# Two levels of scaling and two pair sums placed ahead of the feed-forward part's second mix, on VectorE

### What does this kernel compute?

```python
def _forward(x, state, ...):
    xa = _ln(x, ln1_w, ln1_b)
    sx = concat([state[:, 1:2], xa[:, :-1]], 1) - xa
    m = einsum('blfd,fdc->blfc', tanh((xa + sx*maa_x) @ maa_w1).reshape(B, L, 5, -1), maa_w2)
    xw, xk, xv, xr, xg = (xa + sx*(maa_j + m_j) for j in range(5))
    w = exp(-exp(time_decay + tanh(xw @ decay_w1) @ decay_w2))
    r, k, v, g = xr @ Wr.T, xk @ Wk.T, xv @ Wv.T, silu(xg @ Wg.T)
    # per head of 16 channels, per step of time:
    #   a = k v^T ; out = r (u*a + s) ; s = a + w*s
    y = groupnorm(out) * gn_w + gn_b
    x = x + y * g @ Wo.T
    xc = _ln(x, ln2_w, ln2_b)
    sxc = concat([state[:, 0:1], xc[:, :-1]], 1) - xc
    rr = sigmoid((xc + sxc*fmaa_r) @ fWr.T)          # the second mix
    kk = square(relu((xc + sxc*fmaa_k) @ fWk.T))     # the first mix
    return x + rr * (kk @ fWv.T)
```

### Which lines change?

VectorE's scaling of levels 0 and 1 and its use of pairs 0 and 1 come ahead of the second mix; the use of pair 2 stays behind it. No instruction is added or taken away, and no other engine's program changes.

```diff
                 if nxt and ln != l:
                     start_history()
                 if nxt:
+                    scale_level(m, 0)
+                    scale_level(m, 1)
+                    first_pairs(m, ln, 0, 2)
                     dve.wait_ge(s["v_ready"], m + 1)
                 toward(XC, MX[1], l, V_FR, s["fr_in"])
                 if nxt:
-                    scale_level(m, 0)
-                    first_pairs(m, ln, 0, 1)
-                    scale_level(m, 1)
-                    first_pairs(m, ln, 1, 3)
-                if nxt:
+                    first_pairs(m, ln, 2, 3)
                     scale_level(m, 2)
                     first_pairs(m, ln, 3, 4)
                     scale_level(m, 3)
```

### What does the profiler show before the change?

One profiled execution on the slowest core, in us unless ns is written; L12 is line 12 of the kernel. 1 busy time (PEld: TensorE's weight loads), 2 busy tenths in 40 slices (PEclk: granted clock), 3 DMA queues, 4 the chain that ended last, 5 costly groups with the idle time before them and its releaser, 6 DMA issues.

```text
span 917.2 us, 15416 instructions
## 1 busy us (share of the span) xinstructions
PE 876.7 (96%) x6016; PEld 618.7 (67%) x6016; DVE 683.6 (75%) x1170; ACT 313.5 (34%) x507; POOL 282.2 (31%) x195
## 2 busy tenths in 40 slices
PE   6997999999999999999999999999999999999888
PEld 4674787558775687748876487756877478755754
DVE  4439867987688866978579876988679885798462
ACT  2143233431434314441235324243144423343032
POOL 0445122722235122622127311352225322272000
PEclk9799999999999999999799999999999999999899
DMA  9400000000000004200010300000000000000000
GB/s 342 176 1 1 2 1 0 1 1 0 0 0 0 1 1 138 92 1 2 0 46 22 117 3 1 0 1 24 0 0 0 0 24 2 0 1 24 1 1 23
DMA packets 5076, 24.13 MB, mean 26 GB/s; under 512 B 608, under 2 KB 1248, under 8 KB 2848
## 3 DMA queue, kind: packets, MB, share of 16 engines
q1 hardware_dynamic: 5024, 23.41, 6.9%
HBM read 21.31 MB, written 2.10 MB: 26 GB/s over the span
## 4 chain that ended last, share of the span: by engine, by line
PE 77%; DVE 8%; issue 3%; ACT 1%; POOL 0%; DVEq 0%; ACTq 0%; POOLq 0%
PE PT L566 13%; PE PO L575 7%; PE EX L700 6%; PE EX L688 6%; PE PO L715 6%; PE PO L566 6%; PE PM L575 6%; PE PO L584 5%; PE PM L624 4%; PE PT L665 4%; PE PM L566 4%; PE PO L827 2%; PE EX L638 2%; DVE XC L1003 1%; PE PM L608 1%
## 5 line engine op out<-in xcount | busy, mean ns | idle before, releaser
L274 POOL TENSOR_TENSOR MX<-MX,XA 128x1024 f32<-128x1024 f32 x32 | 72.4, 2273 | 264.3 <-DVE MX L1023 139.4
L306 POOL TENSOR_TENSOR PR<-RB,KB 128x512 f32<-128x512 f32 x80 | 95.7, 1208 | 53.8 <-DVE KB L1044 25.6
L1073 DVE TENSOR_TENSOR RB<-RB,WT 128x512 f32<-128x512 f32 x56 | 55.9, 998 | 24.4 <-ACT KB L420 16.2
L688 PE MATMUL EX<-PR,CONST 64*64 64x512 f32 (+1 forms) x352 | 58.3, 585 | 10.6 <-issue 6.4
L566 PE MATMUL PT<-MX,Wg 128*128 128x256 f32 x256 | 60.9, 386 | 0.1
L566 PE MATMUL PT<-MX,Wk 128*128 128x256 f32 x256 | 59.8, 393 | 0.0
L566 PE MATMUL PT<-XC,Wv 128*128 128x256 f32 x256 | 58.6, 381 | 0.0
L419 ACT ACTIVATE RB<-RB 128x512 f32<-128x512 f32 x56 | 36.2, 646 | 63.4 <-DVE KB L1044 35.0
L1233 DVE TENSOR_TENSOR ST<-EX,CONST 128x512 f32<-128x512 f32 x64 | 41.9, 686 | 21.1 <-PE EX L700 20.1
L575 PE MATMUL PO<-Wo,XM 128*128 128x512 f32 x128 | 57.1, 599 | 0.0
L566 PEld LDWEIGHTS PT<-MX,Wk 128*128 128x128 f32 x256 | 49.4, 196 | 10.1 <-issue 3.3
(11 more groups left out here) (189 smaller groups left out, 1825.4 us busy)
## 6 DMA issues: line engine op xcount, KB each, us to landing
Wk<-squares SPq DMA_DIRECT2D x2, 1024.0 KB, 7.2
Wv<-squares SPq DMA_DIRECT2D x2, 1024.0 KB, 7.0
Wr<-squares SPq DMA_DIRECT2D x2, 1024.0 KB, 8.0
Wg<-squares SPq DMA_DIRECT2D x2, 1024.0 KB, 9.0
Wo<-squares SPq DMA_DIRECT2D x2, 1024.0 KB, 11.6
Wfk<-squares SPq DMA_DIRECT2D x2, 1024.0 KB, 12.5
Wfr<-squares SPq DMA_DIRECT2D x2, 1024.0 KB, 13.7
Wfv<-squares SPq DMA_DIRECT2D x2, 1024.0 KB, 14.6
```

The costliest lines, as they stand in the source:

```text
L274: nc.gpsimd.tensor_tensor(mx[:, :, :, :], mx[:, :, :, :], XA[:, :, :, 1:T + 1], ALU.add).then_inc(s["mixed"], 1)
L306: nc.gpsimd.tensor_tensor(o[:, :].rearrange("p (k t s) -> p k t s", t=h, s=h), r.unsqueeze(3).broadcast_to(shape), k.unsqueeze(2).broadcas ...
L688: last = nc.tensor.matmul(EX[h][to:to + 64, j * BT:j * BT + wide], heads, PR[BUFFER[PAIRS[p][h]]][rows, lo_col:lo_col + wide], start=True, ...
L1073: last = nc.vector.tensor_tensor(halves(RB[(i + 1) % 4][:, :], h)[1], halves(RB[i % 4][:, :], h)[1], wl.unsqueeze(2).broadcast_to([P, nk, ...
```

### What were the times without the change?

| | us |
|---|---|
| median of 3 runs | 918.45 (912.27, 918.45, 933.22) |
| the profiled execution's own time | 919.05 |
| its span | 917.2, granted clock 0.976 |
| TensorE (PE) busy | 876.7 (96%) |
| VectorE (DVE) busy | 683.6 (75%) |
| ScalarE (ACT) busy | 313.5 (34%) |
| GpSimd (POOL) busy | 282.2 (31%) |
| chain that ended last | PE 77%, DVE 8%, issue 3% |

### What was expected?

TensorE, busy 96% of the span, was taken to bound the kernel. Closing its waits would win at most 4.9 us (6.3 by the waits), some might come back, net gain 4.5 us: 914.0 us, between 909 and 920.

### Faster or slower?

Change in run time: +0.98%.

The kernel became slower: the ratio of the time after to the time before is 1.0098 (95% interval 1.007 to 1.0126), a loss of about 1%. The medians of 20 runs each are 925.87 us after and 920.74 us before, only 5.1 us apart. The profiled execution of the changed kernel took 935.65 us (span 933.9, mean granted clock 0.967), which is above its median; its total is therefore not compared with the 917.2 us of before, only its stretches at full clock are.

A forecast was written before the change was run, and what follows sets the result against it.

The forecast's parts named there:

- wasted time on VectorE's uses of pairs 0 and 1: Pair sums on TensorE: gaps ahead of pairs 1 and 2 close, winning at most 4.9 us, or 6.3 us by the waits.
- VectorE would stand ready when pair 0's sums came: VectorE finishes scaling levels 0 and 1 by about 375.3, when pair 0's sums arrive, and uses pair 0 until about 376.6.
- the mix at 2 to 3 us, with nearly no new wait: Second mix, between uses of pairs 1 and 2: takes 2 to 3 us, with nearly no new TensorE wait ahead of pair 3.
- My counter-case: GpSimd's earlier products slow VectorE's mix and scaling over 3.7 us; pairs 3 and 4 wait over 1 us each; 927 us.
- the forecast's own bound: Ahead of pair 3: with the mix at 3.7 us, a new TensorE wait of at worst 0.7 us per tile.
- the 0.7 us won: Gaps ahead of pairs 1 and 2, 0.22 and 0.48 us, close; TensorE runs 0.7 us ahead in each of seven tiles.

### Why was the prediction wrong?

I forecast 914.0 us, a gain of about 0.5% on the 918.45 us of before. The kernel took 925.87 us and is slower by 1.0% (ratio 1.0098, 1.007 to 1.0126). The kernel before took 920.74 us in the larger set of runs, so 2.3 us of the 11.9 us by which I missed lie in the starting value; the rest is the mechanism.

**The main cause.** The second mix of the feed-forward part now stands between VectorE's use of pair 1 and of pair 2, beside GpSimd's level-2 products, and takes 4.07 us there. TensorE may start pair 3 only when pair 2 has been used, and waits 0.92 to 1.09 us for it in every tile, and 0.33 to 0.65 us again ahead of pair 5. Two runs show it. With the use of pair 2 also moved ahead of the mix, and nothing else, the mix took 1.67 us, these gaps were gone but for one of 0.3 us, and at a mean clock of 0.967 the span was 922.5 to 923.4 us in place of 933.9. With the mix left in its place and GpSimd's level-2 products cut to an eighth (part of the computation is left out), it took 1.67 us as well, the gaps were gone, and the ratio to the kernel before fell from 1.0098 to 1.0023 (0.9986 to 1.006); the kernel before with the same cut has 1.0017 (0.998 to 1.0053). So it takes both: the place ahead of a use for which TensorE waits, and the products beside it.

**What was right.** The kernel before wasted time on VectorE's uses of pairs 0 and 1, and the change removed those waits: about 1.05 us in a tile at full clock. That VectorE would stand ready when pair 0's sums came was right too; it waited 1.02 us for them.

**The step that failed: the mix at 2 to 3 us, with nearly no new wait.** I took the mix between the uses of pairs 1 and 2 at 2 to 3 us, though a row of the kernel before had it at 3.72 us beside GpSimd's products, and I took the new wait of TensorE ahead of pair 3 at nearly nothing, at worst 0.7 us. The mix took 4.07 us, and the wait was 0.92 to 1.09 us. My 2 to 3 us lay between that row and the 1.7 us of a mix left alone, and nothing showed that the products would disturb it less in its new place. The mix reads two tensors from SBUF, as do the products. The Trainium skill, "SBUF — State Buffer", section "Who interferes with whom", says that a VectorE instruction with two SBUF inputs contends with a GpSimd instruction that reads SBUF; its section "Summary: rules for kernel authors" adds that the second one to issue waits until the first finishes. The traces agree: one of the mix's four instructions takes 0.48 us alone and 1.26 us (median) in the changed kernel, about the length of one of GpSimd's products (1.3 us), while VectorE's multiply with one input in PSUM stays at 0.68 us beside such products.

**What I left out: VectorE's idle time.** Before, the mix was nearly as slow (3.72 us), but it lay where VectorE would else have waited for much of that time: in the tile read, r was copied 0.5 us after the mix began, and pair 0 was summed 1 us after it ended. After the change VectorE is idle 3.4 us in that place (0.45 for r, 0.66 for ScalarE's copy, 1.02 and 1.25 for the sums of pairs 0 and 1), and the mix comes whole on top, in a stretch where TensorE waits for each use of a pair. I took the mix as work that could be put off to a place with slack; it was filling a hole. This is read from the traces, and no run tests it by itself. The idle time alone did no harm: with the use of pair 2 also ahead of the mix VectorE was idle 3.1 us in that place, and TensorE's pair sums waited less than before (4.5 us in place of 7.1).

**The waits I did not foresee.** The scaling of level 1 now runs beside GpSimd's first two products, which went from 2.81 to 3.42 us, and pair 0 waits for them: 4.2 us in seven tiles against 0.8. The forecast had no term for this. With the scaling of level 1 put behind the use of pair 0 this wait was all but gone, yet the ratio rose to 1.0155 (1.0072 to 1.0238), as the mix came later still (gap ahead of pair 3: 1.78 us); so it is a part of the loss, not its main cause. Ahead of pair 5 TensorE waits for VectorE's use of pair 4. GpSimd starts the level-3 products only when VectorE has scaled level 2, which stands behind the mix (GpSimd idled 5.26 us for it, 1.96 us before); so late, they run beside VectorE's scaling of level 3, whose second multiply takes 1.55 us in place of 0.68, and the use of pair 4 stands behind that. The slower multiply alone is not enough: with the use of pair 2 also ahead of the mix it took 1.55 us as well, but VectorE was earlier, and the gap stood in one tile of seven (0.3 us).

**The sum.** By the named waits the pair sums lose 15.2 us in place of 7.1, 8.1 us more in seven tiles. Whole tiles at full clock are 1.22 and 1.57 us longer, which is 8.5 to 11 us in seven, and the ratio stands for 9 us. My counter-case had 927 us, by a slowdown of mixing and scaling beyond 3.7 us, waits of over 1 us ahead of both pairs 3 and 4, and 1.3 us lost per tile. Its time comes close, partly by luck: pair 3 did wait about 1 us, but pair 4 waited in one tile only (0.32 us), and the rest of the loss stood ahead of pairs 0 and 5. By the forecast's own bound, a mix of 3.72 us again would already have given back the 0.7 us won.

**The clock.** It is not the cause: its mean is 0.9756 after and 0.9752 before, and at 0.976 the spans are 924.3 and 924.4 us against 916.5 to 918.7. It does hide gains, though. The order with the mix behind the use of pair 2 has pair waits of only 4.5 us, but a mean clock of 0.967, and a ratio of 1.0045 (1.0013 to 1.0078). Why that order lowers the clock stays open: with GpSimd's level-2 products cut short the new order has as few waits (4.2 us) and a clock of 0.972, and so has the old order with the same cut.

### What carries over to other kernels?

Before you move work of an in-order engine backwards, ask what it was hiding. If the engine would have waited there anyway, the work was free, and in its new place it takes its full time plus whatever it now collides with. That costs something where another engine waits for what stands right behind it. Take the duration from the slowest row of that instruction beside the same neighbour, not from its time alone, and look for the consumer that waits for the instruction right behind it. Put such work where the engine that it collides with is idle: here, behind the use of pair 2, the same mix took 1.67 us.

### What did the runs show of the hardware?

Where TensorE's clock falls within a tile, it falls some 15 to 20 us after a wait of 0.78 to 0.88 us for VectorE's masks (its multiplies by constant masks) and among matmuls that use only 32 or 64 of the rows or columns, while TensorE is busy (7.93 of 8 us). It does not fall in every tile: the kernel before has the same wait of 0.78 us at 204.07 us, and its granted clock stays at 1.00 up to 432 us. From 220 to 228 us the granted clock was 0.59 in the profile of the order with the mix behind pair 2. In that order, filling the wait with four identity matmuls raised the mean clock from 0.967 to 0.982 and took the ratio to the kernel before from 1.0045 to 0.9967, although it costs 0.88 us per tile. In the old order it raised the clock from 0.973 to 0.979 and left the time as it was (ratio 1.0018, 0.9974 to 1.0062); there the clock still fell to 0.59 at 224 to 228 us. In the old order the rise is small beside the spread of single executions (0.961 to 0.981 without the filling, 0.969 to 0.987 with it). So filling the wait raised the clock clearly in one order, and what else decides when it falls stays open. The Trainium skill, "TensorE: Matmul & The Clock Gate", Part 1, describes the reduced rate as the default that activity lifts; the higher mean clock with the filled wait (0.982 in place of 0.967) agrees with that.

Removing waits of TensorE did not by itself keep its clock up: the order with 4.5 us of pair waits had a mean clock of 0.967, the changed kernel with 15.2 us had 0.976.
